# Two layers of window attention: Q product ahead of K, other queue orders on ScalarE and VectorE, group averages in another PSUM bank

**Trace summary.** One profiled execution on the slowest core, in us unless ns is written; L12 is line 12 of the kernel. 1 busy time (PEld: TensorE's weight loads), 2 busy tenths in 40 slices (PEclk: granted clock), 3 DMA queues, 4 the chain that ended last, 5 costly groups with the idle time before them and its releaser, 6 DMA issues.

```text
span 740.5 us, 36346 instructions; the slowest of 8 cores (737.9 to 740.5 us)
## 1 busy us (share of the span) xinstructions
PE 708.2 (96%) x15440; PEld 613.9 (83%) x15440; DVE 663.4 (90%) x1352; ACT 649.6 (88%) x1442; POOL 578.3 (78%) x642
## 2 busy tenths in 40 slices
PE   4799999999999999999999999999999999999995
PEld 4688888888888888888888888888888888888884
DVE  4689989989999899999999999998998988998994
ACT  1589989989999899989999899998999989989994
POOL 2587887787887889787887788878788878888761
PEclk9899999999999999999999999999999999999998
DMA  7400220011111011111111101000000000010111
GB/s 207 125 20 4 50 56 25 26 47 49 31 48 47 26 48 42 51 35 47 36 42 49 47 26 53 26 14 24 25 14 24 27 16 22 25 37 35 44 38 46
DMA packets 22313, 30.58 MB, mean 41 GB/s; under 512 B 4823, under 2 KB 21000, under 8 KB 22152
## 3 DMA queue, kind: packets, MB, share of 16 engines
q1 hardware_dynamic: 21032, 27.85, 12.5%
q10 hardware_dynamic: 1120, 0.40, 0.2%
HBM read 15.36 MB, written 12.85 MB: 38 GB/s over the span
## 4 chain that ended last, share of the span: by engine, by line
PE 82%; ACT 8%; DVE 4%; issue 3%; DMA 2%; ACTq 0%; SPq 0%; POOL 0%
PE low_banks L776 15%; PE low_banks L802 12%; PE o_banks L818 12%; PE q_bank L830 12%; PE low_banks L788 11%; PE k_bank L764 6%; ACT k_pair L526 3%; PE k_bank L767 3%; PE k_bank L765 3%; PE q_bank L767 2%; PE q_bank L765 2%; PE q_bank L764 2%; ACT probs_t L521 2%; DMA ident<-in_ident 1%; ACT probs L513 1%
## 5 line engine op out<-in xcount | busy, mean ns | idle before, releaser
L471 POOL TENSOR_TENSOR probs<-probs,inv_sums 128x392 f32<-128x392 f32 x256 | 214.6, 851 | 107.8 <-DVE inv_sums L709 100.4
L701 DVE TENSOR_REDUCE sums<-probs 128x8 f32<-128x392 f32 x256 | 140.6, 549 | 11.9 <-ACT probs L513 11.4
L513 ACT ACTIVATE probs<-logits 128x392 f32<-128x392 f32 x256 | 139.8, 546 | 5.5 <-DVE logits L670 5.4
L461 POOL TENSOR_TENSOR xn_lo<-xn,xn_hi 128x392 fp32r<-128x392 f32 x128 | 120.9, 944 | 28.5 <-ACT xn_hi L545 27.0
L670 DVE TENSOR_TENSOR logits<-low_banks,neg_max 128x392 f32<-128x392 f32 x256 | 131.0, 554 | 1.0
L521 ACT COPY probs_t<-low_banks 128x392 f32<-128x392 f32 x256 | 126.3, 494 | 3.0 <-PE low_banks L788 2.9
L662 DVE TENSOR_REDUCE neg_max<-low_banks 128x16 f32<-128x784 f32 x128 | 124.7, 974 | 4.5
L788 PE MATMUL low_banks<-ident,probs 113*113 113x113 f32 x1024 | 123.6, 264 | 2.6 <-POOL probs L471 2.5
L788 PEld LDWEIGHTS low_banks<-ident,probs 113*113 113x113 f32 x1024 | 122.1, 179 | 3.5 <-POOL probs L471 2.8
L776 PE MATMUL low_banks<-k_pair,q_t 64*49 64x98 f32 x4096 | 115.2, 249 | 4.3 <-ACT k_pair L526 4.2
L344 POOL TENSOR_SCALAR xn<-x1r,cur_mean_B,cur_rstd_B 128x392 f32<-128x392 f32 x64 | 109.3, 1708 | 1.3 <-issue 1.3
(11 more groups left out here) (95 smaller groups left out, 1221.5 us busy)
## 6 DMA issues: line engine op xcount, KB each, us to landing
out<-y_t SPq DMA_DIRECT2D x64, 196.0 KB, 1.9
xr<-in_x SPq DMA_DIRECT2D x56, 206.5 KB, 3.4
xr<-in_x SPq DMA_DIRECT2D x8, 295.0 KB, 3.8
bias_tab<-in_bias_rev SPq DMA_DIRECT2D x49, 0.8 KB
mask_tab<-in_mask SPq DMA_DIRECT2D x1, 392.0 KB, 8.0
w_qkv_B<-in_qkv_w_B SPq DMA_DIRECT2D x1, 192.0 KB, 7.4
w_qkv_A<-in_qkv_w_A ACTq DMA_DIRECT2D x1, 192.0 KB, 6.3
group_avg<-in_group ACTq DMA_DIRECT2D x1, 64.0 KB, 3.4
```

The lines of the kernel that those rows point to most:

```text
L471: nc.gpsimd.tensor_tensor(heads, heads, inv, ALU.mult).then_inc(probs_done, 1)
L513: nc.scalar.activation(heads_of(st, half).rearrange("p h j k -> p j h k")[:, :, :, 0:N], logits[:, half], ACT.Exp).then_inc(exp_done, 1)
L701: nc.vector.tensor_reduce(sums[:, 2 * half:2 * half + 2, :].rearrange("p h j -> p (h j)"), heads_of(st, half).rearrange("p h j k -> p (h j ...
```

**Starting point.**

| | before |
|---|---|
| time, median of 3 runs | 743.3 us (743.14 to 743.39) |
| the profiled execution's own time | 742.32 us |
| its span on the slowest core | 740.5 us (cores 737.9 to 740.5) |
| mean granted TensorE clock, share of full speed | 0.986 to 0.991 |
| busy: TensorE matmul | 708.2 us (96%) |
| busy: weight load, overlapping | 613.9 us (83%) |
| busy: VectorE | 663.4 us (90%) |
| busy: ScalarE | 649.6 us (88%) |
| busy: GpSimd | 578.3 us (78%) |
| chain that ended last: TensorE, ScalarE, VectorE | 82%, 8%, 4% |

**Task.**

```python
N, HEADS = 49, 4                       # windows of 7 x 7 tokens, 56 x 56 tokens of 128 channels

def layer(x, shift, table):            # layer A: shift 3, mask; layer B: no shift, relative bias
    xn = group_norm(x)                 # 32 groups of 4 channels, over one whole image
    xw = windows(roll(xn, -shift))     # (64 * 64, 49, 128)
    q, k, v = split_heads(xw @ qkv_w + qkv_b)
    p = softmax(q @ k.T * scale + table)
    out = (p @ v) @ proj_w + proj_b
    return roll(unwindow(out), shift)

x = x + layer_A(x)
x = x + layer_B(x)
```

**Modification.** The Q product goes in front of the K product. On ScalarE the order of a step becomes: queries, high part, first half of the probabilities, odd keys, second half, first exponential, even keys, second exponential; the high part waits for the K product of the strip before, which now is the last reader of `xn_hi`. On VectorE the subtractions, the residual and the first sum go in front of the statistics. The columns of the group averages move from the key bank to the second transpose bank, and their product waits for that bank's copy; the wait for ScalarE's copy of these columns goes in front of the second transpose. The channel statistics of A are aggregated at position 1 of an image, those of B at position 2; both were at 2. The strip statistics of A run one strip further ahead.

```diff
--- before.py
+++ after.py
@@ -43,7 +43,7 @@
 TOTAL = IMAGES * STRIPS
 LAG = 2 * STRIPS
 LEAD = 2 * STRIPS
-STAT_LEAD = LEAD - 3
+STAT_LEAD = LEAD - 2
 GN_EPS = 1e-5
 TABLE_SIDE = 2 * WS - 1
 SCALE = {"A": float(CH) ** -0.5, "B": float(HD) ** -0.5}
@@ -119,7 +119,7 @@
 
 
 
-CHAN, MEAN, PAD, SPREAD, VAR = 2, 3, 3, 4, 4
+CHAN, MEAN, PAD, SPREAD, VAR = {"A": 1, "B": 2}, 3, 3, 4, 4
 
 
 def at_phase(step, phases, body, order="AB"):
@@ -167,7 +167,7 @@
         q_bank, k_bank = [ctx.enter_context(nc.psum_tensor(f"{b}_bank", [128, 512], F32)) for b in ("q", "k")]
         o_banks = ctx.enter_context(nc.psum_tensor("o_banks", [128, 2, 512], F32))
         v_bank, y_bank = pt_banks[:, 0, :], q_bank
-        stat_cols = k_bank[:, TOK:TOK + 2]
+        stat_cols = pt_banks[:, 1, 0:2]
         stat_col = {s: stat_cols[:, i:i + 1] for i, s in enumerate("AB")}
 
 
@@ -304,14 +304,14 @@
         def stat_copy(act):
             return lambda phase, s, image: (mean_copy if phase == MEAN else var_copy)(act, s, image)
 
-        def group_averages(pe, step, nxt):
+        def group_averages(pe, step, prev):
 
             for phase, product in ((MEAN, group_means), (VAR, group_variances)):
                 together = []
                 at_phase(step, (phase,), lambda phase, s, image: together.append((s, image)))
                 if together:
-                    if nxt is not None:
-                        at_least(pe, k_copied, 2 * nxt.n + 2)
+                    if prev is not None:
+                        at_least(pe, pt_copied, 2 * prev.n + 2)
                     product(pe, together)
 
         def stat_copied(pe):
@@ -542,6 +542,7 @@
             def high_part(st):
 
                 at_least(act, norm_done, st.n + 1)
+                at_least(act, k_done, st.n)
                 nc.scalar.copy(xn_hi[:, :].rearrange("p (w q) -> p w q", q=N), windows_of(xn[st.n % 3]))\
                     .then_inc(hi_done, 1)
 
@@ -563,18 +564,19 @@
                 if nxt is not None:
                     if nxt.stream == "B" and nxt.strip == 0:
                         act.wait_ge(weights_ready["B"], 1)
-                    copy_keys(nxt, 0)
                     copy_queries(nxt)
+                if after is not None:
+                    high_part(after)
                 if prev is not None:
                     copy_probs(prev, 0)
-                if after is not None:
-                    high_part(after)
+                if nxt is not None:
+                    copy_keys(nxt, 1)
                 if prev is not None:
                     copy_probs(prev, 1)
                 if cur is not None:
                     exponentials(cur, 0)
                 if nxt is not None:
-                    copy_keys(nxt, 1)
+                    copy_keys(nxt, 0)
                 if cur is not None:
                     exponentials(cur, 1)
                 at_phase(cur, (MEAN, VAR), stat_copy(act), order="BA")
@@ -712,6 +714,12 @@
             def step(u, before, prev, cur, nxt, after, later):
                 if cur is not None:
                     row_max(cur)
+                    subtract_max(cur, 0)
+                    subtract_max(cur, 1)
+                if before is not None:
+                    add_residual(before)
+                if cur is not None:
+                    sum_probs(cur, 0)
                 earlier = step_at(u - 3)
                 if earlier is not None and earlier.stream == "A":
                     x1_stats(earlier)
@@ -723,18 +731,13 @@
                 if cur is not None and cur.stream == "A" and cur.strip + STAT_LEAD < TOTAL:
                     chunk_stats(cur.strip + STAT_LEAD)
                 if cur is not None:
-                    subtract_max(cur, 0)
-                    subtract_max(cur, 1)
-                if before is not None:
-                    add_residual(before)
-                if cur is not None:
-                    sum_probs(cur, 0)
                     invert_sums(cur, 0)
                     sum_probs(cur, 1)
                     invert_sums(cur, 1)
                 if nxt is not None:
                     add_table(nxt)
-                at_phase(cur, (CHAN,), lambda phase, s, image: channel_stats(s, image))
+                for stream in "AB":
+                    at_phase(cur, (CHAN[stream],), lambda phase, s, image: s == stream and channel_stats(s, image))
 
             walk(step)
 
@@ -832,23 +835,23 @@
 
             def step(u, before, prev, cur, nxt, after, later):
                 if nxt is not None:
-                    at_phase(prev, (MEAN, VAR), stat_copied(pe))
                     if nxt.stream == "B" and nxt.strip == 0:
                         pe.wait_ge(weights_ready["B"], 1)
                     at_least(pe, hi_done, nxt.n + 1)
-                    project(nxt, k_bank, 1).then_inc(k_done, 1)
                     at_least(pe, y_taken, nxt.n - 3)
                     project(nxt, q_bank, 0).then_inc(q_done, 1)
+                    project(nxt, k_bank, 1).then_inc(k_done, 1)
                 if prev is not None:
                     if cur is not None:
                         at_least(pe, v_copied, cur.n + 1)
                     transpose_probs(prev, 0)
+                    at_phase(prev, (MEAN, VAR), stat_copied(pe))
                     transpose_probs(prev, 1)
                 if before is not None:
                     project_outputs(before, nxt)
                 if nxt is not None:
                     values(nxt, prev)
-                group_averages(pe, cur, nxt)
+                group_averages(pe, cur, prev)
                 if prev is not None:
                     attend(prev)
                 if nxt is not None:
```

**Outcome.** The edit saved 1.5% of the run time.

The changed kernel takes 732.5 us against 743.2 us: ratio 0.985, 95% interval 0.983 to 0.987. One of its four executions took 805.1 us, with the cores of one die at a lower granted clock, and from here on every time and difference leaves such executions out of the median, which makes 732.1 us against 743.2 us. That is faster by 1.5%, and within 0.4 us of the predicted 732.5 us.

The account below looks back on a forecast made before the run. The prediction took TensorE to bound the interleaved stretch. Moving the averages (7.7 us) and splitting the channel statistics (3.3 us) gave 743.3 - 11 = 732.3 us; it predicted 732.5 us, range 729 to 738.

Parts of the forecast that it names:

- the averages wait for the key copy, and moving them gives 18 x 0.43 = 7.7 us: Steps with a group average: of 0.75 us excess, 0.43 us is wait for the second key copy; saved in 18 steps, 7.7 us.
- channel statistics in two steps give 3.3 us, nearly all of 0.52 us in seven steps: VectorE aggregating both layers in one step delays the logits; splitting, with subtractions ahead of statistics, removes nearly all 0.52 us: 3.3 us.
- the ordinary step stays at 5.36 us, as swapping Q and K moves no work: Interleaved stretch on TensorE: no idle time before an ordinary step's products, so its length from key product to key product stays 5.36 us.
- The strongest way to the other side: ScalarE's even-key copy, held up by the high part's wait, comes 0.5 us later; 128 steps grow about 0.2 us: 758 us; chance "little".

**Why the prediction was right, and where only the sum was.**

**The outcome and its main cause.** The changed kernel is 11.1 us faster (743.2 to 732.1 us). The main cause is the bank of the group averages: moved alone, in the kernel before, it took the time from 742.7 to 731.6 us, 11.2 us. The rest of the change comes to about nothing, because a shorter ordinary step and the channel statistics in two steps are paid back by new stops of TensorE and by VectorE's new order.

**The step: the averages wait for the key copy, and moving them gives 18 x 0.43 = 7.7 us.** The mechanism is right, the size was off: it is 11.2 us. I took the 0.32 us from the average's start to the next product as its own cost. But that was a restart after idle time. In a stream that keeps going, a step with an average takes 5.48 us against an ordinary 5.36, so the average costs 0.12 us, and the wait that could be saved was 6.11 - 5.48 = 0.63 us, 18 times.

**The step: channel statistics in two steps give 3.3 us, nearly all of 0.52 us in seven steps.** Right in kind, somewhat large: alone it gave about 2 us. Six steps, not seven, aggregated both layers, and one step of 5.88 us became two of 5.47 and 5.46, so 0.2 of 0.5 us stays.

**The step: the ordinary step stays at 5.36 us, as swapping Q and K moves no work.** Wrong. It fell to 5.27 us, in about 80 of the 127 intervals between attention products of each core, some 9 us in all. No work went, but a wait did: the output product, which overwrites the query bank, began 0.04 us after the query copy ended, with no idle time drawn before it. With the queries copied first, the copy ends 0.55 us ahead of the product. With only the order of Q and K and of ScalarE's queue changed, the ordinary step is at 5.27 us too, and with VectorE's old order put back into the changed kernel it stays there, so it is the first and not VectorE's order.

**Not in the prediction: what ate that gain.** The order of Q and K and of ScalarE's queue alone left the time at 743.2 us against 742.7 (ratio 1.0009, 0.9993 to 1.0024). The averages, in that run still in the key bank, waited longer for their keys (6.2 to 6.3 us a step in place of 6.11), which the bank's move cures in the full change. What isn't cured are stops of TensorE with no releaser, 0.3 to 2.4 us each, mostly in the middle of the score products: 6.4 us a core in the changed kernel, none before. After 8 of the 26 stops of 1 us or more the granted clock fell to 0.50, after one of 1.66 us for 3.4 us. With one stand-alone wait less in each step (550 in the program in place of 675) and the same 5.27 us step, these stops fall to 0.3 us a core and the time to 722.0 us, 10.1 us less. Of these 10.1 us the stops are 6.1 and the half clock behind them at most 2.2; the rest is not explained. With as many waits (669) but a step of 5.36 us, in the kernel before, there are none, and the time is 743.1 us. So in these runs the stops came with both, the longer instruction stream and the shorter step, and hardly or not at all with one of them.

What TensorE lacks in such a stop is instructions. All 45 stops stand 256 rows of its instruction stream, or a multiple of that, from one another (within a row; such a place is called a border here), and each ends 1.2 to 1.6 us after a packet of 16,384 bytes of its instruction queue has landed. The packet starts before the stop does, but late: 4.6 us after TensorE passed the border before (in the middle of the 45), where other packets start after 1.2 us. Within 1.6 us of the landing TensorE passed 132 of 944 borders in the changed kernel and 2 of 944 in the one before. The same holds for all 57 such stops in the three other kernels that have them: each stands at such a border and ends 1.2 to 1.7 us after a landing. The Trainium skill, page "Runtime: NRT & Kernel Launch", section on instruction fetch mechanics, says that an engine's instructions are refilled in blocks of 16 KiB, 256 instructions, while the current block is executed, and holds the crossing from one block to the next to be mostly hidden. The profile agrees on the block, with 123 packets of 2.02 MB in the instruction queue (16.4 KB each), about one in each 5.9 us, and on the hiding in the kernel before; in the changed one the refill shows in 45 stops. Why the packets start late with the longer stream and the shorter step is not shown. The run with one wait less also moved that wait to another place in the step; the number of instructions and the place were not separated.

**Also not in the prediction: VectorE's new order costs time in the steps of A alone.** Two strip statistics now stand between the first sum and its reciprocal, so that GpSimd ends its second half 0.27 us after TensorE is ready for the second transposes; some steps of 5.36 us became 5.68. With VectorE's queue put back in the changed kernel the first 16 intervals between attention products take 88.3 us in place of 90.4, and the time was 729.5 in place of 732.1 us, with intervals that overlap. I had expected this reordering to help.

**The strongest way to the other side** was that the copy of the even keys, now last of ScalarE's copies, would come 0.5 us later and make every step longer (758 us). It didn't come: from the first product of the step to the end of that copy it was 4.21 us before and is 4.29 us now. The scores began at 359.96, behind a copy that ended at 359.81, and the interval between attention and score products grew by less than 0.1 us (0.74 to 0.82 us), which is within the 5.27.

**The sum as measured:** 11.2 us (bank) + 2 (channel statistics) + about 9 (ordinary step) less about 10 (stops and what follows them) less 2 to 3 (VectorE's order) is about 10 us, against 11.1 measured; effects taken one at a time need not add up, and in the run with Q first alone the bank's wait was the longer one. The prediction had 7.7 + 3.3 + 0 = 11. That its total was right is luck: the gains that it left out or took too small and the stops that it left out were of one size.

**What to carry to other kernels.**

An instruction that begins within some hundredths of a microsecond of the end of the copy that it waits for is waiting, also where no idle time is drawn before it; look for such pairs before writing that a reordering moves nothing. The cost of a small instruction is to be read where the engine doesn't stop around it: here 0.12 us, not the 0.32 us that it seems to take after a wait. When an engine that has been made to run without slack stops with no releaser, look whether its stops lie multiples of 256 rows of its stream apart and whether a packet of its instruction queue has just landed; then count its stand-alone waits. In these programs a second wait on one instruction made an instruction more, and moving it to a neighbour with none gave 10 us.

**What the runs showed of the hardware.**

- TensorE stopped for 0.3 to 2.4 us inside groups of matmuls with no wait. It did so with a step of 5.27 us and 669 to 675 stand-alone waits in its stream, hardly (0.3 us a core) at 5.27 us with 550, and not at all at 5.36 us with either 552 or 669.
- All 102 such stops of the four kernels that have them stand at one place of a stretch of 256 rows of TensorE's stream (row 187 to 189) and end 1.2 to 1.7 us after a packet of 16,384 bytes of its instruction queue has landed. In the changed kernel the packets of the stops took 1.0 us as the others did, and started 3.0 to 5.6 us after TensorE passed the same place 256 rows earlier, where the others started after 1.2 us (in the middle).
- A stop of 1.66 us was followed by 3.4 us at a granted clock of 0.50 (matmuls of 0.53 us in place of 0.34), others of 0.85, 1.30, 1.46 and 1.78 us by a granted clock of 1.00.
